# Field-pair products: the fourth batch-on-partitions group from stage 12 on, with a new order of products

### What does this kernel compute?

```python
e = jnp.stack([tbl_f[ids[:, f]] for f in range(32)], axis=1)   # 512 x 32 x 64, f32
p, q = e[:, ROW], e[:, COL]                                    # the 496 pairs of fields
z = jnp.sum(jnp.einsum('bpj,ipj->bpi', p, kernel) * q, axis=-1)  # kernel 64 x 496 x 64
h = jnp.concatenate([z, dense_ctx], axis=1)                    # 496 + 16 = 512 columns
h = jnp.maximum(h @ W_top1 + b_top1, 0.0)                      # 512 x 512
h = jnp.maximum(h @ W_top2 + b_top2, 0.0)                      # 512 x 256
y = h @ W_top3                                                 # 256 x 1
```

### What does the change do?

The fourth group of wide products begins at stage 12 in place of stage 14. That turns four blocks into four wide products: 52 wide products in place of 48, 144 tiles in place of 152 (18 groups in place of 19). The letters of the new PLAN hold 34 s and 18 g, those of the old 32 and 16. The other lists are set to the new order.

```diff
-WIDE_GROUPS = ((4, 6), (6, 9), (8, 11), (10, 14))
+WIDE_GROUPS = ((4, 6), (6, 9), (8, 11), (10, 12))
 WIDE_K = (4, 5, 6, 7)
 WIDE_LATE_K = (8, 9, 10, 11)
-PLAN = ("f", "fb", "fbb", "bfdbb", "bfbbb", "bbfbbb", "bbsfbbs", "bbdssfbbb", "bsbbbsfbb", "sbbsbsfbsb", "gsbbsfbbbbs",
-        "bsgbgsgbdfsbb", "bbgbssbbsbsfg", "gbsbbgsgsfbbbb", "bsbsbbbssggsfbg", "bgdbbbbbbsgsggss")
+PLAN = ("f", "fb", "fbb", "bfdbb", "bfbbb", "bbfbbb", "sbbfbbs", "bdssbfbbb", "bsbsbbfbb", "sbbsbfsbbs",
+        "bbbssbfsbbs", "bsbbsdgfgsbbg", "sbbggsgsbbssf", "bgbsbgsggbfsbs", "bbbbbgssgfbsggs", "bdgbbbsbbbsgsggs")
 QUARTERS = 4
-QUARTERS_BEFORE = (0, 0, 0, 0, 0, 0, 0, 1, 9, 21, 29, 38, 55, 71, 82, 101)
-
-CHUNKS_AFTER = ((9, 26), (14, 95))
-SHARED_AFTER = 109
-
-PIECES_BEFORE = (88, 88, 88, 96, 96, 104)
+QUARTERS_BEFORE = (0, 0, 0, 0, 0, 0, 0, 3, 10, 22, 29, 42, 55, 77, 90, 104)
+
+CHUNKS_AFTER = ((9, 27), (15, 108))
+SHARED_AFTER = 112
+
+PIECES_BEFORE = (92, 92, 96, 96, 96, 96, 104)
 BUFS = {"b": 8, "s": 3, "g": 4}
 MAIN_BUFS = 10
```

### What does the profiler show before the change?

The page is one execution under the profiler, slowest core; times in us unless marked ns, Lnnn a source line. Parts: engine busy times, 40 slices in busy tenths (PEclk is TensorE's granted clock), DMA queues, the critical chain, the costliest instruction groups (busy, mean ns, idle before and its releaser), DMA issues.

```text
span 217.3 us, 4366 instructions
## 1 busy us (share of the span) xinstructions
PE 202.2 (93%) x1276; PEld 97.9 (45%) x1276; DVE 165.1 (76%) x172; ACT 152.1 (70%) x1069; POOL 155.0 (71%) x223
## 2 busy tenths in 40 slices
PE   0388899999999999999999999999999999999894
PEld 0134463333345344446346354645336533654373
DVE  1499347776978997898998988989898978880043
ACT  2135413202097999999999899999999994699410
POOL 1777777777877777777778887887888888685000
PEclk9999999999999999999999999999999999999999
DMA  5999999711111111111111001101100000000000
GB/s 147 247 305 384 398 393 369 214 25 25 28 32 24 28 28 27 29 27 24 33 26 27 0 2 25 28 2 23 28 2 0 5 2 0 3 0 0 2 0 0
DMA packets 8960, 16.08 MB, mean 74 GB/s; under 512 B 3067, under 2 KB 3707, under 8 KB 8937
## 3 DMA queue, kind: packets, MB, share of 16 engines
q1 hardware_dynamic: 5334, 12.32, 17.2%
q0 software_dynamic: 3328, 3.41, 7.4%
q10 hardware_dynamic: 274, 0.07, 0.2%
HBM read 15.80 MB, written 0.00 MB: 73 GB/s over the span
## 4 chain that ended last, share of the span: by engine, by line
PE 92%; DMA 3%; DVE 2%; issue 1%; SPq 1%; ACT 1%; DVEq 0%
PE slot L645 31%; PE slot L654 21%; PE z_ps L676 16%; PE f_ps L614 8%; PE slot L695 7%; PE f_ps L632 4%; PE slot L740 3%; DMA early<-tbl 3%; PE slot L661 2%; DVE early L529 1%; DVE slot L535 1%; SPq L359 0%; ACT early L503 0%; ACT e_pair L476 0%; PE f_ps L706 0%
## 5 line engine op out<-in xcount | busy, mean ns | idle before, releaser
L566 DVE TENSOR_TENSOR prod<-slot,e_pair 128x1024 f32<-128x1024 f32 x72 | 84.6, 1216 | 14.5 <-PE slot L645 14.4
L466 ACT ACTIVATE prod<-prod 128x64 f32<-128x64 f32 x352 | 84.2, 240 | 14.0 <-DVE prod L561 13.9
L645 PE MATMUL slot<-e_pair,k_sb 64*128 64x512 f32 x288 | 72.3, 612 | 0.0
L466 ACT ACTIVATION_READ_ACCUMULATOR prod<-prod 128x1 f32 x352 | 65.8, 187 | 0.0
L427 POOL TENSOR_TENSOR k_sb<-k_sb 128x512 f32<-128x512 f32 (+4 forms) x80 | 48.5, 606 | 6.5 <-DVE k_sb L561 1.5
L404 POOL DMA_INDIRECT gathered<-tbl,ids_sb x40 | 38.5, 963 | 15.9 <-issue 11.3
L654 PE MATMUL slot<-k_sb,e_pair 64*128 64x256 f32 x384 | 48.7, 386 | 0.2 <-issue 0.2
L654 PEld LDWEIGHTS slot<-k_sb,e_pair 64*128 64x128 f32 x384 | 35.7, 186 | 22.0 <-DVE prod L566 10.5
L466 ACT ACTIVATE early<-early 128x64 f32<-128x64 f32 x160 | 38.3, 240 | 1.2 <-DVE early L561 1.2
L645 PEld LDWEIGHTS slot<-e_pair,k_sb 64*128 64x128 f32 x288 | 25.0, 186 | 29.7 <-DVE prod L566 14.2
L404 POOL DMA_INDIRECT kept<-tbl,ids_sb x32 | 31.3, 979 | 9.8 <-issue 9.8
(11 more groups left out here) (50 smaller groups left out, 121.7 us busy)
## 6 DMA issues: line engine op xcount, KB each, us to landing
early<-tbl SPq DMA_DIRECT2D x6, 240.0 KB
early<-w SPq DMA_DIRECT2D x1, 1024.0 KB, 7.0
k_sb<-k_pairs SPq DMA_DIRECT2D x1, 960.0 KB, 22.1
k_sb<-k_pairs SPq DMA_DIRECT2D x1, 896.0 KB, 22.0
k_sb<-k_pairs SPq DMA_DIRECT2D x1, 832.0 KB, 20.1
early<-small_ids SPq DMA_DIRECT2D x3, 256.0 KB
k_sb<-k_pairs SPq DMA_DIRECT2D x2, 384.0 KB, 10.3
k_sb<-k_pairs SPq DMA_DIRECT2D x1, 768.0 KB, 18.7
```

The costliest lines, as they stand in the source:

```text
L466: last = nc.scalar.activation(rows[:, c, j, p, :], rows[:, c, j, p, :], ACT.Copy, accum_out=wide_rows(l, g, 2 * q + j, c, p)[:, 0:1])
L566: nc.vector.tensor_tensor(to.rearrange("p (f b) -> p f b", f=2), ps[:].rearrange("p (f b) -> p f b", f=2), other, ALU.mult).then_inc(mults ...
L645: last = nc.tensor.matmul(ps[:, f * B:(f + 1) * B], k_sb[rows, n, :], e_pair[rows, l, :], start=True, stop=True)
```

### What were the times without the change?

| what | before |
| --- | --- |
| median of 3 runs | 218.86 us (218.62 to 219.27) |
| profiled execution's own time; its span | 219.06 us; 217.3 us |
| busy: PE, DVE, ACT, POOL | 202.2, 165.1, 152.1, 155.0 us |
| DVE busy in 100:120, 120:140, 140:160, 160:180 us | 18.49, 18.49, 18.48, 17.93 us of 20 |
| POOL busy in the same stretches | 15.56, 16.69, 16.52, 18.01 us of 20 |
| ACT busy in the same stretches, and in 180:195 | 19.94, 18.85, 19.94, 19.95; 10.13 us of 15 |
| ACT row sums (L466) | 512 activations, from 59.65 to about 201.9 us |
| POOL, in order | gathers to 117.7, then sums with 16 more gathers, to 198.93 us |

### What was expected?

VectorE paced the products, but the end was set by TensorE, ScalarE and GpSimd meeting before the last turn. GpSimd's later end moved that turn from 202.09 to near 205.1: 218.86 + 3.0 gave 221.9 us, range 220.6 to 223.6.

### Faster or slower?

Run time went up by 1.8%.

The kernel after takes 222.83 us (222.76 to 222.85, 4 runs), beside 218.93 us for the kernel before: ratio 1.0177, 95% interval 1.016 to 1.0195. It is slower by 3.9 us. The profiled execution took 222.85 us, its span 221.0 us.

A forecast was written before the change was run, and what follows sets the result against it.

The forecast's parts named there:

- GpSimd as the floor: GpSimd's row sums before the last turn: two added sums of 3.74 us, 1.49 us of waiting absorbed, end 204.9 at earliest.
- ScalarE can carry its two: ScalarE's two added row sums, 3.84 us each: starting 2.5 us earlier and losing a 4.9 us wait, ending about 201.
- TensorE's shorter products are hidden behind VectorE: Product stages: four blocks made wide shorten TensorE's work, but VectorE sets the pace at 1.13 us per product.
- GpSimd's four buffers: Late GpSimd sums hold products back: the tenth, at stage 13, waits perhaps 3 us; VectorE's end moves some 2 us.
- TensorE level with GpSimd near 204 to 205: TensorE's 10.5 us of layer products, behind VectorE's later end, finish at 204 to 205; bad case 1 to 2 us more.

### Why the prediction came out as it did

The change made the kernel slower, 222.83 us after 218.93. The forecast was 221.9 us, in a range of 220.6 to 223.6; the direction held, and the path to it held only in part. That the number came so near is partly luck: the forecast rested on GpSimd's end, which lay 1.4 us ahead of the end that bound, and the lateness of ScalarE, which it put at nothing, happened to be of nearly the same size.

**Main cause.** ScalarE's row sums fell behind, and its three buffers handed that on to VectorE at once. The chain of work that ended last, on TensorE for 92% of the span before, runs after the change on ScalarE without a break from 86.87 to 158.63 us. By the end of stage 13 the new order asks ScalarE for 26 sums, the old one for 23 (the s in its letters), at 3.84 us each. VectorE waited five times, 3.55 us in all, for these sums; it began its last product 3.5 us later (196.57 in place of 193.04 us), and the dense layer on TensorE started 3.8 us later.

The new order stood close behind: it set the turn of stage 13's fields last in stage 12, directly behind a group of eight select sums. In the full change this is not seen to cost anything by itself, as ScalarE was later still; once sums were made lighter, VectorE waited 2.13 us there. With most of two sums left out on each of ScalarE and GpSimd the kernel took 221.31 us (ratio to before 1.0113 in place of 1.0177); with that turn two products forward as well, 220.29 (1.0044). These steps together recover 0.0133 of 219 us, 2.9 of the 3.9 us. Neither part is worth much alone: lightening ScalarE's two sums alone gave 221.93 us, 0.9 less, and moving the turn in the full change left its last product where it was (196.63 us; the kernel took 222.58), because the next wait took over each time.

**GpSimd as the floor: right in its sum, not what bound.** The prediction added two sums of 3.74 us to an engine with 1.49 us to spare and put its end at 204.9; it ended at 204.49. But it put the end of the run on this, and TensorE reached the last turn only at 205.88 us, waiting for nobody. With two of GpSimd's sums lightened and nothing else the time was 222.61 us, ratio 1.0182: no gain. Had the products not been late, GpSimd would have set the turn near 204.7 us, an estimate by which about 2.6 us of loss stood ready behind the main cause.

**"ScalarE can carry its two": the step that failed.** The sum looked only at when ScalarE would end, put at about 201. Its own terms (201.9, two sums of 3.84, less 2.5 and 4.9) give 202.2; ScalarE ended near 203.5, still before TensorE needed it. But with three buffers late sums stop VectorE at once: it waited 3.55 us in stages 11 to 13, long before the end. An end that fits says nothing of the middle, and there the table of the kernel before had a sign: ScalarE was busy for 78.68 of the 80 us from 100 to 180, 1.3 us short of full. The start was over-estimated a little too: the first sum began at 57.63 us in place of 59.65, 2.0 us sooner and not 2.5, since it now waited for GpSimd's clearing of the rows:

```profile
57.63 0.26 ACT L466 ACTIVATE prod<-prod 128x64 f32<-128x64 f32 x1 [6.78 <-POOL early L396]
```

The Trainium skill, page "Perfetto Trace Analysis", section "Optimization Strategy", says that a gap that keeps coming back on the engine that should be saturated can mean too few buffers for the next tile. The trace agrees in part: the five waits of VectorE, 3.55 us, end when one of ScalarE's three buffers has been summed. Whether a fourth buffer would have helped is not shown, as no run added one, and ScalarE was busy for 39.86 of the 40 us from 120 to 160.

**"TensorE's shorter products are hidden behind VectorE": right, but the order was left out.** The prediction counted products and never asked what stands next to what. In the new order the select sums, the turn, ScalarE's copy and the next block ran in series at the end of stage 12 (from 138.38 to 142.78 us with the sums on ScalarE and GpSimd lightened), and VectorE waited 2.13 us for it.

**GpSimd's four buffers: the wrong size and place.** Some 3 us were forecast for GpSimd's tenth product, at stage 13. Measured there was no wait for GpSimd: the product began at 153.46 us, 3.7 us behind the sum that frees its buffer (149.72). The one wait was 0.44 us at its fourteenth, in stage 14. The products were already 3 to 4 us late, so the buffers had time to come free. With ScalarE's two sums lightened alone, the wait at the fourteenth grew to 2.00 us.

**TensorE level with GpSimd near 204 to 205: nearly right, for the wrong reason.** TensorE came at 205.88. VectorE's end moved by 3.5 us, where about 2 had been forecast from GpSimd's buffers; it was ScalarE's late sums.

What stays open: with the sums lightened and the turn moved, 0.44% (1.0 us) is left, and no run tells how much of the 2.9 us recovered is due to GpSimd's lighter sums. VectorE's trace has longer waits behind TensorE there (1.34 us in stage 10, where a turn follows select sums; 1.27 in stage 12; 1.35 in stage 14), but no run undid these.

### What carries over to other kernels?

When a side engine gets more work, compare its progress with the producer's at every point where a buffer comes round, not only its end with the end of the run: here an engine that finished 2 us ahead of need still held the producer up by 3.55 us in the middle. Keep a product or two between work that only has to be done some time (select sums) and a short chain that the next stage waits for (turn, copy, first block). And when two waits follow each other closely, removing one shows little until the other is gone, so remove them together before either is ruled out.

### What was not expected of the hardware?

A wait that the profile put down to TensorE (1.27 us) ended with a sum of ScalarE: the product started at 112.98 us, just after the last accumulator read of the buffer that it overwrites. Where the named engine has long been done, the buffer's last reader is the one to look up. And the whole-span shares hid the tight engine: ScalarE is busy for 72% of the span (159.8 of 221.0 us), less than VectorE's 75%, yet in the stages that cost the time it has next to no pause:

```profile
120.00:160.00 40.00, 37.80 (x250) 18.91 (x247) 35.02 (x32) 39.86 (x315) 33.81 (x57) 1.00 0.07 13
```

(From the view by windows: the window, its length, and the busy us of TensorE, its weight loads, VectorE, ScalarE and GpSimd with instruction counts, then granted clock, share and rate of DMA. ScalarE is busy for 39.86 of 40 us, VectorE for 35.02; in the kernel before it was 38.79 and 36.97.) The Trainium skill, page "Perfetto Trace Analysis", section "Identifying the Most-Contended Engine", finds the bottleneck engine by occupancy, the share of time that an engine is busy, for ScalarE as for VectorE. Over the whole span that ranks ScalarE (72%) below VectorE (75%); in the window it ranks ScalarE first of the two.
